# Head 6's output tiles and the quads of the last attention rearranged, and the masked half of even score rows dropped

### What is the reference?

```python
q = (x @ w_q).reshape(b, n, HEADS, DIM_HEAD).transpose(0, 2, 1, 3)
k = (x @ w_k).reshape(b, n, HEADS, DIM_HEAD).transpose(0, 2, 1, 3)
gates = jax.nn.sigmoid((x @ w_gate).reshape(b, n, HEADS, EXPERTS).transpose(0, 2, 1, 3))
sel = jnp.argmax(gates, axis=-1)
gm = jax.nn.one_hot(sel, EXPERTS, dtype=x.dtype) * gates
values = jnp.einsum('bhne,ehdk,bnd->bhnk', gm, value_experts, x)
sim = jnp.einsum('bhid,bhjd->bhij', q * SCALE, k)
causal_mask = jnp.triu(jnp.ones((n, n), dtype=bool), 1)
sim = jnp.where(causal_mask, jnp.finfo(sim.dtype).min, sim)
attn = jax.nn.softmax(sim, axis=-1)
out = jnp.einsum('bhij,bhjk->bhik', attn, values)
out = jnp.einsum('bhne,ehkd,bhnk->bhnd', gm, output_experts, out)
return out.sum(axis=1)
```

### What was edited?

In every head, a row of scores is (i + 1) tiles wide where an even row took i + 2, the last of which was wholly masked; the causal mask is one square block; the block of a quad that would hold the masked columns isn't transposed, and its product with the values covers 128 of the 256 queries. In the last attention, rows with i % 4 of 2 or 3 get probability buffers of their own, so that four rows can be held, and the steps of a quad are dealt out over two row steps by the table `DUE`; ScalarE takes a row's exponential ahead of that row's quad steps. Head 6 has 16 tiles beside the last attention (rows 6 to 10) where it had 8, and one after it; head 5's 17 tiles run in rows 1 to 5 where they took rows 1 to 6. The scatter of head 7's first 8 row tiles stands ahead of head 6's tile 12, and that of its last two ahead of tile 16. The second half of head 7's output weights is split in one go after the attention. Some buffers move.

```diff
@@ -86,13 +86,13 @@
 WORDS = -(-CAP // JOBS)
 OROW = 2 * DH + 1
 LOW, MID, HIGH = [0, 1, 2, 3], [4, 5, 6, 7], [8, 9, 10, 11]
-LAST_SLOTS = RING
+LAST_SLOTS = 12
 XT_SLOTS = 2 * KT * NP // HALF
 FAR_SLOTS = XT_SLOTS + RING
 BASE = 64
 HALF_EXPERTS = EXPERTS // 2
 Y_SET, Y_LAST = 6, 7
-BESIDE = 8
+BESIDE = CAP - 1
 
 
 def is_last(h):
@@ -231,7 +231,7 @@
         raw = r.put("raw", [P, RAW, HALF], F32)
         ident = r.put("ident", [P, P], F32)
         ident_b = r.put("ident_b", [P, P], BF16)
-        causal = r.put("causal", [P, 2, 2 * P], BF16)
+        causal = r.put("causal", [P, P], BF16)
         rank = r.put("rank", [P, EXPERTS], F32)
         ones = r.put("ones", [P, BLOCKS], F32)
         rowstat = r.put("rowstat", [P, 4, 2], F32)
@@ -340,13 +340,14 @@
 
         assert ring_hi_at == 4 * HALF * XT_SLOTS and ring_lo_at == ring_hi_at + 4 * HALF * RING
         far_hi = at("far_hi", 0, [P, FAR_SLOTS, HALF], F32R)
-        far_lo = at("far_lo", 4 * HALF * LAST_SLOTS, [P, FAR_SLOTS, HALF], F32R)
-        r = Region(2 * 4 * HALF * LAST_SLOTS)
+        far_lo = at("far_lo", 4 * HALF * RING, [P, FAR_SLOTS, HALF], F32R)
+        r = Region(4 * HALF * (RING + LAST_SLOTS))
         last_s_hi = r.put("last_s_hi", [P, 2, JOBS, P], F32R)
         last_s_lo = r.put("last_s_lo", [P, 2, JOBS, P], F32R)
         o_rows = [at("o_rows", sorted_at, [P, TILES, OROW], F32), r.put("o_rows_6", [P, TILES, OROW], F32),
                   r.put("o_rows_7", [P, TILES, OROW], F32)]
-        y_far = r.put("y_far", [P, D], F32)
+        y_far = at("y_far", 4 * HALF * LAST_SLOTS, [P, D], F32)
+        prob_last = [r.put("prob_2", [P, 7 * P], F32), r.put("prob_3", [P, 8 * P], F32)]
         assert r.next <= 8 * KT * NP
         y_set = y_prob + y_own + [y_picked]
         y_last = y_own + [y_picked, at("y_ring_hi", ring_hi_at + 12 * 4 * HALF, [P, D], F32),
@@ -650,6 +651,12 @@
             for b in of:
                 wait(eng, y_out[b], 16 * y_before(h + 1, 0, b))
 
+        def prob_of(g, i, of):
+
+            if g == HEADS - 1 and i % 4 >= 2:
+                return prob_last[i % 4 - 2][:, of]
+            return prob[:, i % 2, of]
+
         def y_free(eng, h, j):
 
             b = j % y_cycle(h)
@@ -660,13 +667,20 @@
                 eng.wait_ge(value_done, 10 * (h + 3))
 
         first, second = HEADS - 3, HEADS - 2
-        units = {1: [(first, j) for j in range(0, 3)], 2: [(first, j) for j in range(3, 6)],
-                 3: [(first, j) for j in range(6, 9)], 4: [(first, j) for j in range(9, 12)],
-                 5: [(first, j) for j in range(12, 15)], 6: [(first, j) for j in range(15, CAP)],
-                 **{7 + i: [(second, 2 * i), (second, 2 * i + 1)] for i in range(4)}}
-        groups_after = {1: (first, 1), 2: (first, 2), 3: (first, 3), 4: (first, 4), 6: (second, 0), 7: (second, 1)}
-        chunks_at_last = {1: ("O", second, 4, 6), 2: ("O", second, 6, 8),
-                          **{4 + i: ("O", second + 1, i, i + 1) for i in range(4)}}
+        counts = {1: (3, 0), 2: (3, 0), 3: (4, 0), 4: (4, 0), 5: (3, 0), 6: (0, 3), 7: (0, 4), 8: (0, 3), 9: (0, 2), 10: (0, 4)}
+        units, begun = {}, [0, 0]
+        for i, pair in counts.items():
+            units[i] = []
+            for n in range(2):
+                units[i] += [(first + n, begun[n] + j) for j in range(pair[n])]
+                begun[n] += pair[n]
+        assert begun == [CAP, BESIDE]
+        groups_after = {1: (first, 1), 2: (first, 2), 3: (first, 3), 4: (first, 4), 5: (second, 0), 6: (second, 1),
+                        7: (second, 2), 9: (second, 3), 10: (second, 4)}
+        chunks_at_last = {1: ("O", second, 4, 6), 2: ("O", second, 6, 8), 4: ("O", second + 1, 0, 1),
+                          5: ("O", second + 1, 1, 2), 6: ("O", second + 1, 2, 3), 7: ("O", second + 1, 3, 4)}
+        DUE = {2: [(0, 0), (0, 1)], 3: [(0, 2)], 4: [(1, 0), (1, 1)], 5: [(1, 2), (1, 3)], 6: [(2, 0), (2, 1), (2, 2)],
+               7: [(2, 3), (2, 4)], 8: [(3, 0), (3, 1), (3, 2)], 9: [(3, 3), (3, 4), (3, 5)], 10: [(4, k) for k in range(7)]}
 
         def chunks_in_attention(g):
@@ -800,16 +814,14 @@
                       allow_small_or_imprecise_dtypes=True).then_inc(consts, 1)
             pool.memset(ident[:, :], 0.0).then_inc(consts, 1)
             pool.memset(ident_b[:, :], 0.0).then_inc(consts, 1)
-            pool.memset(causal[:, :, :], 0.0).then_inc(consts, 1)
+            pool.memset(causal[:, :], 0.0).then_inc(consts, 1)
             pool.wait_ge(consts, 8)
             for m in (ident, ident_b):
                 pool.affine_select(out=m[:, :], in_=m[:, :], compare_op=ALU.not_equal, fill=1.0, base=0,
                                    pattern=[[-1, P]], channel_multiplier=1).then_inc(consts, 1)
-            for i in range(2):
-
-                pool.affine_select(out=causal[:, i, :], in_=causal[:, i, :], compare_op=ALU.is_ge, fill=NEG,
-                                   base=P * i, pattern=[[-1, 2 * P]], channel_multiplier=1).then_inc(consts, 1)
-            pool.wait_ge(consts, 12)
+            pool.affine_select(out=causal[:, :], in_=causal[:, :], compare_op=ALU.is_ge, fill=NEG, base=0,
+                               pattern=[[-1, P]], channel_multiplier=1).then_inc(consts, 1)
+            pool.wait_ge(consts, 11)
 
             pool.memset(scratch[:, 3:4], 0.0).then_inc(dyn_src, 1)
@@ -928,7 +940,7 @@
                 scatter_y(HEADS - 3, j)
             take_ids(HEADS - 2)
             for j in range(CAP):
-                if j == BESIDE - 2:
+                if j == BESIDE - 4:
                     scatter_rows(HEADS - 1, 0)
                 if j == BESIDE:
                     scatter_rows(HEADS - 1, 1)
@@ -1068,10 +1080,11 @@
                 n = 10 * g + i
                 act.wait_ge(neg_done, n + 1)
 
-                wait(act, pT_pe, 15 * g + (i // 2) * (i // 2 + 1) // 2)
+                m = i // 2 if g < HEADS - 1 else max(i // 2 - 1, 0)
+                wait(act, pT_pe, 15 * g + m * (m + 1) // 2)
                 if i == 1 and 2 <= g < HEADS - 1:
                     sums_sent(act, g - 2, (0, 1))
-                act.activation(prob[:, i % 2, 0:w], bank[:, 2:5, :].rearrange("p b c -> p (b c)")[:, 0:w], ACT.Exp,
+                act.activation(prob_of(g, i, slice(0, w)), bank[:, 2:5, :].rearrange("p b c -> p (b c)")[:, 0:w], ACT.Exp,
                                bias=rowstat[:, 0, i % 2:i % 2 + 1], scale=SCALE,
                                accum_out=rowstat[:, 1, i % 2:i % 2 + 1]).then_inc(exp_done, 1)
@@ -1099,7 +1112,7 @@
                     if ready:
                         pT_hi_parts(*ready)
                     if i < TILES:
-                        exps(g, i, (i // 2 + 1) * 2 * P)
+                        exps(g, i, (i + 1) * P)
                     if ready:
                         o_part(*ready)
                     if i == 0 and g:
@@ -1110,22 +1123,21 @@
             def last_attention(g):
 
                 for i in range(TILES + 1):
-                    ready = due(g, i)
                     mine = units.get(i, [])
-                    steps = ready[1] + 1 if ready else 0
-                    if not steps and i < TILES:
-                        exps(g, i, (i // 2 + 1) * 2 * P)
-                    for k in range(max(steps, len(mine))):
-                        if k < steps:
-                            pT_hi_part(*ready, k)
+                    steps = DUE.get(i, [])
+                    if i < TILES:
+                        exps(g, i, (i + 1) * P)
+                    for k in range(max(len(steps), len(mine))):
+                        if k < len(steps):
+                            q, j = steps[k]
+                            if j <= q:
+                                pT_hi_part(g, q, j)
+                            if j == q + 2:
+                                o_part(g, q)
                         if k < len(mine):
                             y_part(*mine[k])
-                        if k == steps - 1 and i < TILES:
-                            exps(g, i, (i // 2 + 1) * 2 * P)
                     if i in groups_after:
                         s_hi_part(*groups_after[i])
-                    if ready:
-                        o_part(*ready)
                     if i == TILES - 1:
                         rows_part(g, 0, 0, 8)
                     if i in chunks_at_last:
...
@@ -1204,8 +1216,8 @@
             rows_part(HEADS - 2, 0)
             last_attention(HEADS - 1)
             rows_part(HEADS - 1, 1, 8, TILES)
-            s_hi_part(HEADS - 2, BESIDE // JOBS)
-            output(HEADS - 2, {BESIDE + i: ("O", HEADS - 1, 4 + i, 5 + i) for i in range(4)}, BESIDE)
+            y_part(HEADS - 2, BESIDE)
+            split_hi(act, "O", HEADS - 1, 4)
             s_hi_part(HEADS - 1, 0)
             output(HEADS - 1)
@@ -1264,16 +1276,20 @@
                     pe.wait_ge(pT_lo_done, nj + 1)
                     for jj in range(2):
                         u = 2 * j + jj
```

(75 more changed lines are left out.)

### Where does the old version spend its time?

The page is one execution under the profiler, slowest core; times in us unless marked ns, Lnnn a source line. Parts: engine busy times, 40 slices in busy tenths (PEclk is TensorE's granted clock), DMA queues, the critical chain, the costliest instruction groups (busy, mean ns, idle before and its releaser), DMA issues.

```text
span 1454.8 us, 24112 instructions
## 1 busy us (share of the span) xinstructions
PE 1286.7 (88%) x8180; PEld 1106.5 (76%) x8180; DVE 985.3 (68%) x1929; ACT 627.6 (43%) x1171; POOL 440.5 (30%) x528
## 2 busy tenths in 40 slices
PE   5678897998899999999999999999999999967764
PEld 4446575787699998997998898899799889944643
DVE  7676886877457654776676686587667667766543
ACT  4667786312311222434443444443434444445442
POOL 4355575000000001106303601620630360055466
PEclk9899999999999999999999999999999999989787
DMA  7000200232704002318415722831841572047468
GB/s 241 1 1 8 53 2 22 81 116 81 226 40 121 16 1 48 105 29 153 126 37 103 142 71 46 157 106 30 149 130 37 93 139 84 24 97 163 76 130 138
DMA packets 127279, 124.43 MB, mean 86 GB/s; under 512 B 99479, under 2 KB 99479, under 8 KB 125111
## 3 DMA queue, kind: packets, MB, share of 16 engines
q1 hardware_dynamic: 105015, 76.56, 18.1%
q0 software_dynamic: 22144, 46.32, 18.0%
HBM read 62.43 MB, written 90.69 MB: 105 GB/s over the span
## 4 chain that ended last, share of the span: by engine, by line
PE 60%; DVE 13%; issue 4%; DMA 3%; ACT 2%; POOL 0%; POOLq 0%; DVEq 0%; ACTq 0%; SPq 0%
PE bank L692 12%; PE bank L693 12%; PE bank L694 12%; PE bank L1393 5%; PE bank L1553 4%; PE bank L1554 3%; DVE rowstat L2033 2%; PE bank L1267 2%; PE bank L1490 2%; DMA out_dram<-y_own,tok 2%; PE bank L1491 2%; DVE pT_lo L2058 2%; PE bank L1268 1%; PE bank L1275 1%; DVE picked L2006 1%
## 5 line engine op out<-in xcount | busy, mean ns | idle before, releaser
L692 PE MATMUL bank<-ring_hi,xT_hi 128*128 128x256 f32 (+1 forms) x1440 | 453.2, 315 | 5.1 <-DVE y_own L2126 4.1
L694 PE MATMUL bank<-ring_hi,xT_lo 128*128 128x256 f32 (+1 forms) x1440 | 430.1, 299 | 0.0
L693 PE MATMUL bank<-ring_lo,xT_hi 128*128 128x256 f32 (+1 forms) x1440 | 429.9, 299 | 0.0
L692 PEld LDWEIGHTS bank<-ring_hi,xT_hi 128*128 128x128 f32 x1440 | 279.8, 194 | 16.3 <-issue 9.2
L694 PEld LDWEIGHTS bank<-ring_hi,xT_lo 128*128 128x128 f32 x1440 | 278.8, 194 | 7.3
L693 PEld LDWEIGHTS bank<-ring_lo,xT_hi 128*128 128x128 f32 x1440 | 279.7, 194 | 3.7
L1083 ACT ACTIVATE pT_hi<-bank 128x512 fp32r<-128x512 f32 x120 | 71.7, 598 | 189.7 <-PE bank L1275 189.7
L914 POOL DMA_INDIRECT out_dram<-y_prob,tok x30 | 46.8, 1558 | 318.7 <-ACT y_prob L1175 310.0
L1074 ACT ACTIVATE prob<-bank,rowstat 128x256 f32<-128x256 f32 (+4 forms) x80 | 72.1, 901 | 145.7 <-DVE rowstat L2037 145.3
L914 POOL DMA_INDIRECT out_dram<-y_own,tok x72 | 113.7, 1580 | 56.4 <-DVE y_own L2126 20.4
L2033 DVE TENSOR_REDUCE rowstat<-bank 128x1 f32<-128x256 f32 (+4 forms) x80 | 76.4, 955 | 76.3 <-PE bank L1494 75.5
(11 more groups left out here) (250 smaller groups left out, 2736.2 us busy)
## 6 DMA issues: line engine op xcount, KB each, us to landing
raw<-L_ffn_value_experts_dram SPq DMA_DIRECT2D x128, 128.0 KB, 2.8
raw<-_ffn_output_experts_dram SPq DMA_DIRECT2D x128, 128.0 KB, 2.8
o_dram<-o_sorted SPq DMA_DIRECT2D x8, 1096.5 KB, 7.2
o_sorted<-o_dram SPq DMA_DIRECT2D x7, 1096.5 KB, 5.6
h<-in_x_dram SPq DMA_DIRECT2D x9, 512.0 KB, 5.6
xres<-in_x_dram SPq DMA_DIRECT2D x9, 512.0 KB, 3.3
out_dram<-xres SPq DMA_DIRECT2D x9, 512.0 KB, 2.6
raw<-in_L_gnn_W_dram SPq DMA_DIRECT2D x16, 256.0 KB, 4.4
```

Of the source, the lines that this page charges most:

```text
L692: return [pe.matmul(acc_ap, w_hi, m_hi_ap, start=start, stop=False), pe.matmul(acc_ap, w_hi, m_lo_ap, start=False, stop=False), pe.matmul( ...
L693: pe.matmul(acc_ap, w_hi, m_lo_ap, start=False, stop=False),
L694: pe.matmul(acc_ap, w_lo, m_hi_ap, start=False, stop=stop)]
```

### How fast was the old version?

| what | value |
|---|---|
| time, median of 3 runs | 1457.77 us (1455.02 to 1462.01) |
| profiled execution, its own time | 1456.64 us |
| its span | 1454.8 us |
| TensorE busy | 1286.7 us (88%) |
| VectorE busy | 985.3 us (68%) |
| ScalarE busy | 627.6 us (43%) |
| GpSimd busy | 440.5 us (30%) |
| granted TensorE clock, mean | 0.959 of full speed |
| chain that ended last | TensorE 60%, VectorE 13%, issue 4%, DMA 3%, ScalarE 2% |
| load of a head's sorted rows, median of 7, issue to landing | 5.6 us |
| scatter of one row tile into the sorted buffer (from 1283 us on), median to landing | 2.3 us |

### What happened to the run time?

The edit saved 0.51% of the run time.

| | before | after | ratio |
|---|---|---|---|
| time, median | 1459.8 us (1455.02 to 1462.01) | 1450.9 us (1447.14 to 1452.7) | 0.9949, 95% interval 0.9934 to 0.9964 |
| span of the profiled execution | 1454.8 us | 1448.0 us | |

What follows compares the result with a forecast made beforehand. The prediction took GpSimd's output scatters to set the end after the last attention, and TensorE to be full in the other seven heads. Terms 12 - 7 + 5 gave 10 us off: 1448 us, range 1436 to 1462.

Steps and rivals of the forecast that it cites:

- Behind the last attention: From head 7's last row scatter to its first output scatter: only latency counts, some 14 us in place of 26.6, 12 us won.
- The other heads: In the other seven heads, where TensorE is full: narrower products and fewer transposes, 15 us if time follows columns, 5 us counted.
- The last attention: Eight added tiles at 2 us each cost 16 us; four row buffers and evenly dealt steps return 9: 7 us lost.
- The strongest way to the other side: Eight tiles lengthen the last attention by 20 us, waiting for one bank pair; narrow products gain nothing: 1466 us; slower given 0.13.

### Why the time came out as forecast though two steps of the forecast did not hold

**The cause.** The net gain comes from the dropped masked halves; by the traces the rearrangement loses somewhat more in the last attention and in GpSimd's queue (19.0 us) than it wins behind them (13.1 us). With the dropped halves alone the kernel took 1444.45 us against 1457.62 (ratio 0.9908, 0.9877 to 0.9939); with the rearrangement alone it took 1463.55 against 1458.53 (1.0036, 1.0023 to 1.005). One times the other is 0.9944; the whole change has 0.9949. The forecast was 1448 us, as the sum 12 - 7 + 5 of what it said for the part behind the last attention, the last attention, and the other heads. By the two traces the parts are 13.1, -19.0 (13.4 us in the attention and 5.6 us in GpSimd's queue behind it) and +12.7. That the total, 6.8 us, lies near the forecast's 10 is luck: two errors, 12 us too little lost and 8 us too little won, cancel for the most part.

**Behind the last attention: right.** The forecast said that with head 6's tiles gone from there only the latency of head 7's rows counts, 14 us in place of 26.6 between the last row scatter and the first output scatter. The trace has 14.0 us: 7.6 us to the first transposes of the loaded rows (1394.98 to 1402.56 us), where the forecast had 2.3 + 5.6, and 6.4 us from there to the scatter, where it had 6. The whole stretch from the last row scatter to the end went from 66.1 to 53.0 us.

**The other heads: direction right, size wrong.** The forecast priced the dropped columns at 15 us in full and counted 5, since no row showed a product of 128 columns and its start might be held by the weight load or a fixed cost. From the first attention to the last, first row maximum to first row maximum, the two kernels with wide rows took 815.9 and 815.8 us, the six executions with narrow rows 802.0 to 807.7: 8 to 14 us for the seven heads. TensorE was busy 784.68 of the 820 us from 430 to 1250 us in the kernel before, 96% (over all of the stretch ahead of 1250 us it is 1147.15 us, 92%). Part of the 8 to 14 us is TensorE's granted clock, which differs between executions. Heads in which it was 1.00 took 121.4 us with wide rows and 120.1 with narrow ones; from this difference of 1.3 us we estimate 9 us for seven heads. With the dropped halves alone the kernel gained 9 to 18 us by the interval of its ratio, which has room for the estimate and for the 12.7 us.

So the dropped columns gave more than the 5 us counted and less than the 15 priced. Summed from the traces of before and after over the seven heads, the distance from TensorE's starts to the next ones, without its waits (38 us in both), fell from 37.4 to 33.6 us for the transposes, from 49.7 to 46.6 for the scores, from 4.8 to 3.6 for the masks and from 54.6 to 51.7 for the value products. Of the last some 1.8 us were lost again, 0.05 us at each of 35 places, in the products behind the narrow pairs. There the start was held, as the forecast had feared: the two products of a pair were followed after 0.06 and 0.11 us, and the wide product behind them after 0.17 us in place of 0.12. The weight loads of the pair and of the two wide products behind it, in the kernel after:

```profile
1211.74 0.19 PEld L1282 LDWEIGHTS bank<-pT_hi,vv 128*128 128x128 f32 x1
1211.86 0.19 PEld L1284 LDWEIGHTS bank<-pT_lo,vv 128*128 128x128 f32 x1
1211.96 0.19 PEld L706 LDWEIGHTS bank<-ring_hi,xT_hi 128*128 128x128 f32 x1
1212.08 0.19 PEld L707 LDWEIGHTS bank<-ring_lo,xT_hi 128*128 128x128 f32 x1
```

They begin 0.12, 0.10 and 0.12 us apart, hardly closer than the 0.12 us among wide products. That fits a start held by its load; no run separates it from a fixed cost. The Trainium skill, in "TensorE: Matmul & The Clock Gate", section "Back-to-back issue gap", gives about 81 ns for each product of 128 columns in a stream of weight loads and matmuls. The trace agrees, as far as a pair can show it: the 0.06 and 0.11 us behind its two products are 0.085 us on average. For a single product the same section of the Trainium skill gives N/2.4 + 2.5 ns at the higher clock, by which we estimate 56 ns at 128 columns and 109 ns at 256. The 0.06 us behind the first of a pair and the 0.12 us behind a wide product lie near these.

**The last attention: wrong, and this is the step that failed.** The forecast took 2 us for each of the eight added tiles and gave 9 us back for four probability rows and evenly dealt steps, 7 us lost. The tiles cost 1.2 to 1.5 us each, somewhat less than thought. But nothing came back: with all of that kept and only the tiles put where they had been, the attention took 102.2 us, with the narrow rows and none of it 102.4. (Whether it helps beside 16 tiles was not run.) TensorE's granted clock is not the reason: it was 0.78 and 0.75 in these two, and 0.80 and 0.84 in the two traces of the whole change, whose attention is longer, 114.5 and 111.6 us. TensorE idled 30 us there before and 33 us after; the added tiles came on top of the idle time. Why it did not fill is not shown. What the trace shows is how TensorE waits, as the work of a row passes through three engines. Four lines of the kernel after, in row 5:

```profile
1317.60 0.94 DVE L2050 TENSOR_REDUCE rowstat<-bank 128x1 f32<-128x768 f32 x1
...
1318.77 0.90 ACT L1087 ACTIVATE prob<-bank,rowstat 128x768 f32<-128x768 f32 x1 [1.90 <-DVE rowstat L2054]
...
1319.66 0.59 ACT L1187 ACTIVATE y_own<-bank 128x512 f32<-128x512 f32 x1
...
1320.43 0.49 PE L1569 MATMUL bank<-ring_hi,last_s_hi 128*128 x1 [2.42 <-ACT y_own L1187]
```

VectorE's maximum releases ScalarE's exponential; the copy of an output tile stands behind that exponential; and TensorE waits 2.42 us for the copy, because the tiles beside the attention share one pair of banks. The waits of TensorE (line, what ended the wait, us in total, times, longest) in the last attention of the kernel after begin so:

```profile
PE bank L1569 <- ACT y_picked L1187: 12.5, 4, 5.2
PE bank L1569 <- ACT y_own L1187: 7.2, 4, 2.4
...
PE bank L1540 <- DMA o_sorted<-o_dram: 2.3, 1, 2.3
```

The first two are tile copies, and so are 5.0 us for `y_far` that are left out here: 24.7 us in all. The load of head 6's rows is a new wait: its tiles now begin one row earlier, and the load isn't there yet. The waits for copies are the largest, but they are not what lengthened the stage. With the tiles put back where they had been TensorE waited 23.8 us for ScalarE's tile copies, in an attention of 102.2 us. With the exponential put behind the row's quad steps it waited 1.3 us for them, and the attention still took 111.7 us, against 114.5 and 111.6 with it ahead; waits for VectorE, for exponentials and for the load took their place. What sets the length of the stage stays open.

**What the forecast left out: GpSimd's queue.** Four of the added tiles are sent ahead of head 7's last two row tiles. The rows were ready at 1386.08 us and taken up at 1392.50; from ready to sent it took 8.9 us where it had taken 3.3. With those rows moved ahead of the tiles the kernel took 1445.76 us against 1457.62 (0.9907, 0.9884 to 0.9931), the wait fell to 1.8 us, and 3.5 us were lost again behind it, where head 7's first tile waited 5.65 us for its buffer. The Trainium skill says, in "TensorE: Matmul & The Clock Gate", section "Architectural detail: the array is 16× 32×32, not 1× 128×128", that the queues of ScalarE, of VectorE and of each of GpSimd's cores strictly hand out first what was put in first. The trace of GpSimd agrees: two row tiles lay ready for 6.4 us while the queue ahead of them ran.

**The strongest way to the other side** was named as an attention 20 us longer with no gain from the narrow products, 1466 us. The first of these nearly happened, 13.4 us in the attention and 5.6 us in the queue; the kernel in which the second holds too, with wide rows, took 1463.55 us.

### What carries over to other kernels?

Time one part of a bundled change by itself before you keep the rest: here columns that need not be computed gave 13 us by the medians, and the rearrangement beside them took 5 us of it away. Do not count an engine's idle time as room for more work before a run has shown it. Nor is the longest wait in a list the limit by itself: here 24.7 us of waits for copies fell to 1.3, and the stage took 111.7 us where it had taken 111.6 to 114.5. When work is moved ahead of an end, look at every in-order queue that it passes: what it now stands in front of may be what sets the end.

### What did the runs show of the hardware that was not expected?

The distance between two heads' attentions took different values in one execution and with one program: in the profiled kernel after the attentions of heads 1 to 6 begin at 566.55, 688.25, 808.36, 929.99, 1050.12 and 1170.29 us, that is after 121.7, 120.1, 121.6, 120.1 and 120.2 us. TensorE's granted clock goes with it (each line: the window and its length, the busy time of TensorE, its weight loads, VectorE, ScalarE and GpSimd, the granted clock, the share and rate of DMA):

```profile
688.25:808.36 120.11, 114.69 (x820) 105.03 (x820) 83.99 (x145) 52.08 (x92) 37.59 (x30) 1.00 0.45 96
808.36:929.99 121.63, 116.22 (x820) 106.59 (x820) 83.83 (x144) 52.08 (x92) 39.00 (x30) 0.99 0.47 99
925.20:928.60 3.40, 3.40 (x17) 3.40 (x18) 0.97 (x2) 0.00 (x0) 2.79 (x3) 0.50 0.97 158
```

The heads of 120.1 and 120.2 us had a clock of 1.00. In the head of 121.6 us it stood for 3.4 us at 0.50, the lower of its two levels (1.2 and 2.4 GHz), and products of 256 columns followed each other there after 0.21 us in place of 0.12. Just before, TensorE had waited 0.91 and 1.00 us for tile copies; but the head before has the same two waits, 0.90 and 1.00 us, without a fall, so what makes the clock fall is not shown. With the last rows sent early one head took 124.3 us, at 0.96. In the kernel before, with wide rows, heads took 121.4 us at 1.00, 122.8 at 0.99 and 124.5 at 0.97.

Together with an earlier part that varies too (the first attention begins at 465.4 to 472.9 us), this moves the start of the last attention between 1269.1 and 1277.5 us in six executions of kernels that do the same work up to there. So a term that is read from a single pair of traces is to be compared at the same granted clock.
